# Expert stage of an attention and mixture-of-experts kernel: stationary weights with 448-token blocks in place of 128-token tiles

## The diff under test

The expert stage works on blocks of 448 rows (four groups of 112), at least one block for each expert. Gate and up take 128 hidden units of the weights as stationary operand and 448 tokens as moving columns, so the hidden values come out with hidden units on partitions and go to the down projection without a transpose. Down keeps hidden values stationary, 112 tokens at a time, and 256 output columns moving. The weights of the next expert are split in six pieces of 1024 columns beside the first block of each expert, from one raw buffer whose pieces are reloaded one by one; before there were two. The scaling by the mean weight moves from GpSimd into ScalarE's read of PSUM, GpSimd issues four indirect adds for each block, and the pad rows (448 behind each expert's last row) are written by one DMA for each expert on SyncE's queue, from a constant in DRAM. The experts are unrolled, each with one block loop.

The diff, cut; most removed lines stand in the kernel above and are left out here:

```diff
-TILE = 128
+GRP = 4
+ROWS = 112
+TILE = GRP * ROWS
 MAXT = -(-TOK // TILE)
-REGION = MAXT * TILE + TILE
+REGION = (MAXT + 1) * TILE
 RW = D + 1
 MAXTILES = TOPK * TOK // TILE + E
 NEG = -1e30
-HF = FC // 2
-HALF = FF // 2
-THIRDS = 3
 WT = DC * FF
-WC = 512
-CH = WT // WC
-WCH = THIRDS * CH
-WE = THIRDS * WT
+WC = WT // 2
+WCH = 6
+WE = 3 * WT
...
+    pads = np.zeros((TILE, RW), np.float32)
+    pads[:, D:] = (TOK + np.arange(TILE, dtype=np.int32))[:, None].view(np.float32)
+    return c, rows, pads
...
+        xin = sb("xin", [ROWS, GRP, RW])
+        idnext = sb("idnext", [ROWS, GRP], I32)
+        idnow = sb("idnow", [ROWS, GRP], I32)
         x_hi = sb("x_hi", [P, DC, TILE], F32R)
         x_lo = sb("x_lo", [P, DC, TILE], F32R)
...
+        act = sb("act", [P, 2, TILE])
+        h_sb = sb("h_sb", [P, 2, TILE])
         h_hi = sb("h_hi", [P, FC, TILE], F32R)
         h_lo = sb("h_lo", [P, FC, TILE], F32R)
...
+        y_sb = sb("y_sb", [ROWS, GRP, D])
...
@@ SyncE's program @@
             sp.wait_ge(s_wlo, WCH)
...
+            for k in range(WCH):
+                sp.dma_start(w_raw[:, k * WC:(k + 1) * WC], ffw[1][:, k * WC:(k + 1) * WC]).then_inc(s_raw[k], 16)
             store_x2(NPAIR - 1)
+            def write_tail(e):
+                n = sp.value_load(counti[0:1, e:e + 1], min_val=0, max_val=TOK)
+                row = nc.s_assert_within(n + e * REGION, 0, E * REGION - TILE)
+                sp.dma_start(slots[bass.ds(row, TILE), :].rearrange("(p g) w -> p (g w)", g=GRP),
+                             padrows.rearrange("(p g) w -> p (g w)", g=GRP)).then_inc(s_tails, 16)
+            sp.wait_ge(s_tail, 1)
+            write_tail(0)
             sp.wait_ge(s_first, 1)
...
             for e in range(E):
                 lo = sp.value_load(first[0:1, e:e + 1], min_val=0, max_val=MAXTILES)
                 hi = sp.value_load(first[0:1, e + 1:e + 2], min_val=0, max_val=MAXTILES)
...
+                if e == 0:
+                    for q in s_scat:
+                        sp.wait_ge(q, 16 * TOPK * 2 * (NPAIR // 2))
+                sp.wait_ge(s_tails, 16 * (e + 1))
                 with sp.Fori(lo, hi) as t:
...
+                    sp.wait_ge(s_xt[DC - 1], t + 1)
                     sp.wait_ge(s_id, t + 1)
                     row = nc.s_assert_within(e * REGION + (t - lo) * TILE, 0, E * REGION - TILE)
...
+                    sp.dma_start(xin[:, :, :].rearrange("p g w -> p (g w)"),
+                                 slots[bass.ds(row, TILE), :].rearrange("(p g) w -> p (g w)", g=GRP)
+                                 ).then_inc(s_in, 16)
+                if e + 1 < E:
+                    write_tail(e + 1)
             total = sp.value_load(first[0:1, E:E + 1], min_val=1, max_val=MAXTILES)
...
+            taken = sp.to_reg(total + 1)
+            sp.wait_ge(s_xt[DC - 1], taken)
+            sp.wait_ge(s_id, taken)
+            sp.dma_start(xin[:, :, :].rearrange("p g w -> p (g w)"),
+                         slots[0:TILE, :].rearrange("(p g) w -> p (g w)", g=GRP)).then_inc(s_in, 16)
+            added = sp.to_reg(16 * GRP * total)
             sp.wait_ge(s_pad, 16)
             sp.wait_ge(s_out, 16 * NPAIR)
             sp.wait_ge(s_add, added)
...
@@ TensorE's program @@
             def tile_transpose(t):
                 pe.wait_ge(s_in, 16 * (t + 1))
                 for c in range(DC):
...
+                    for g in range(GRP):
+                        m = pe.transpose(b_xt[c][:, g * ROWS:(g + 1) * ROWS], xin[:, g, c * P:(c + 1) * P],
+                                         ident[0:ROWS, 0:ROWS])
+                    m.then_inc(s_xt[c], 1)
+            def hidden(par, t, f):
+                cols = slice(f * P, (f + 1) * P)
                 for which, banks, done in ((0, b_gate, s_gate), (1, b_up, s_up)):
                     wh, wl = wpart(w_hi[par])[which], wpart(w_lo[par])[which]
...
+                    o = banks[f % 2][:, 0:TILE]
+                    for c in range(DC):
+                        if f == 0 and which == 0:
+                            pe.wait_ge(s_xlo, DC * t + c + 1)
+                        pe.matmul(o, wh[:, c, cols], x_hi[:, c, :], start=(c == 0), stop=False)
+                        pe.matmul(o, wh[:, c, cols], x_lo[:, c, :], start=False, stop=False)
+                        m = pe.matmul(o, wl[:, c, cols], x_hi[:, c, :], start=False, stop=(c == DC - 1))
+                    m.then_inc(done, 1)
+            def project_down(par, t, f):
+                pe.wait_ge(s_hlo, FC * t + f + 1)
+                if f == 0:
+                    pe.wait_ge(s_y, 2 * t + 2)
                 wh, wl = wpart(w_hi[par])[2], wpart(w_lo[par])[2]
...
+                for g in range(GRP):
+                    o = b_y[g // 2][0:ROWS, g % 2 * D:(g % 2 + 1) * D]
                     for k, (left, right) in enumerate(((h_hi, wh), (h_hi, wl), (h_lo, wh))):
...
+                        m = pe.matmul(o, left[:, f, g * ROWS:(g + 1) * ROWS], right[:, f, :],
+                                      start=(f == 0 and k == 0 and g % 2 == 0), stop=(f == FC - 1 and k == 2),
+                                      skip_group_check=True)
+                    if f == FC - 1 and g % 2:
+                        m.then_inc(s_down, 1)
+            def block(t, par):
+                for f in range(FC):
+                    if f >= 2:
+                        pe.wait_ge(s_h, FC * t + f - 1)
+                    if f == FC - 1:
+                        tile_transpose(t + 1)
+                    hidden(par, t, f)
+                    if f >= 3:
+                        project_down(par, t, f - 3)
+                for f in range(FC - 3, FC):
+                    project_down(par, t, f)
             pe.wait_ge(s_first, 1)
             tile_transpose(0)
...
+            for e in range(E):
+                lo, hi, _ = tiles_of(pe, e)
+                pe.wait_ge(s_wlo, WCH * (e + 1))
+                with pe.Fori(lo, hi) as t:
+                    block(t, e % 2)
...
@@ ScalarE's program @@
             def x_high(t):
...
+                for c in range(DC):
+                    a.wait_ge(s_xt[c], t + 1 + c)
+                    nc.scalar.copy(x_hi[:, c, :], b_xt[c][:, 0:TILE]).then_inc(s_xhi, 1)
+            def silu(t, f):
+                a.wait_ge(s_gate, FC * t + f + 1)
+                nc.scalar.activation(act[:, f % 2, :], b_gate[f % 2][:, 0:TILE], ACT.Silu).then_inc(s_act, 1)
+            def hidden_high(t, f):
+                a.wait_ge(s_h, FC * t + f + 1)
+                nc.scalar.copy(h_hi[:, f, :], h_sb[:, f % 2, :]).then_inc(s_hhi, 1)
+            def weights_high(e, par, k):
+                a.wait_ge(s_raw[k], 16 * (e + 1))
+                cols = slice(k * WC, (k + 1) * WC)
+                nc.scalar.copy(w_hi[1 - par][:, cols], w_raw[:, cols]).then_inc(s_whi, 1)
+            def reload(e, k):
+                a.wait_ge(s_wlo, WCH * (e + 1) + k + 1)
+                a.dma_start(w_raw[:, k * WC:(k + 1) * WC],
+                            ffw[e + 2][:, k * WC:(k + 1) * WC]).then_inc(s_raw[k], 16)
+            def take_output(t, e):
+                a.wait_ge(s_idnow, t + 1)
+                a.wait_ge(s_mean, 1)
+                for n in range(GRP // 2):
+                    a.wait_ge(s_down, 2 * t + n + 1)
+                    nc.scalar.activation(y_sb[:, 2 * n:2 * n + 2, :].rearrange("p g d -> p (g d)"),
+                                         b_y[n][0:ROWS, :], ACT.Copy, scale=meanw[0:ROWS, e:e + 1]
+                                         ).then_inc(s_y, 1)
+            def step(t, e, par, split, again):
+                for f in range(FC):
+                    silu(t, f)
+                    hidden_high(t, f)
+                    if split and f < WCH:
+                        weights_high(e, par, f)
+                    if split and again and 1 <= f <= WCH:
+                        reload(e, f - 1)
+                a.wait_ge(s_up, FC * (t + 1))
+                x_high(t + 1)
+                take_output(t, e)
+            def expert(e, par, again):
+                lo, hi, end = tiles_of(a, e)
+                step(lo, e, par, True, again)
+                with a.If(end - lo), a.Fori(lo + 1, hi) as t:
+                    step(t, e, par, False, False)
+            def last_expert(e, par):
+                lo, hi, _ = tiles_of(a, e)
+                with a.Fori(lo, hi) as t:
+                    step(t, e, par, False, False)
             x_high(0)
...
+            for e in range(E - 1):
+                expert(e, e % 2, e + 2 < E)
+            last_expert(E - 1, 1)
...
@@ VectorE's program @@
             def x_low(t):
...
+                for c in range(DC):
+                    v.wait_ge(s_xhi, DC * t + c + 1)
+                    V.tensor_tensor(x_lo[:, c, :], b_xt[c][:, 0:TILE], x_hi[:, c, :], ALU.subtract).then_inc(s_xlo, 1)
+            def take_ids(t):
                 v.wait_ge(s_in, 16 * (t + 1))
...
+                V.tensor_copy(idnext[:, :], xin[:, :, D:RW].rearrange("p g w -> p (g w)").bitcast(I32)
```

(197 more changed lines are left out.)

110 lines of the change are left out of this document (9 added, 101 removed).

## The program it belongs to

```python
def _L0_ffn_ref(x, router_w, gate_w, up_w, down_w):
    ...
    logits = xf @ router_w.T
    probs = jax.nn.softmax(logits, axis=-1)
    topk_p, topk_i = jax.lax.top_k(probs, TOP_K)          # TOP_K = 2
    topk_p = topk_p / topk_p.sum(axis=-1, keepdims=True)
    def body(out, inputs):
        e, gw, uw, dw = inputs
        sel = topk_i == e
        mask = sel.any(axis=-1)
        w_tok = (topk_p * sel).sum(axis=-1)
        cnt = mask.sum().astype(xf.dtype)
        mean_w = jnp.where(cnt > 0, w_tok.sum() / jnp.maximum(cnt, 1.0), 0.0)
        h = jax.nn.silu(xf @ gw.T) * (xf @ uw.T)
        eo = h @ dw.T
        out = out + mask[:, None].astype(xf.dtype) * eo * mean_w
        return (out, None)
    ...
x = x + _L0_xattn_ref(_layernorm(x, axis=-1), ctx_1024, ctx_1024, ...)
x = x + _L0_ffn_ref(_layernorm(x, axis=-1), ...)          # x: (16, 100, 256)
```

## Baseline

| | value |
|---|---|
| time, median of 3 runs | 530.38 us (530.26 to 531.0) |
| the profiled execution: span | 528.9 us |
| PE busy | 476.4 us (90%) |
| DVE busy | 321.5 us (61%) |
| ACT busy | 265.6 us (50%) |
| POOL busy | 186.4 us (35%) |
| from 240 to 520 us: PE, DVE, ACT, POOL busy | 274.7, 148.8, 120.0, 89.4 us of 280 |
| granted TensorE clock from 212 to 224, 224 to 232, 240 to 520 us | 0.50, 0.58, 1.00 |
| tiles of the expert stage (executions of its lines L1245 and L1250) | 30 |
| first gate matmul, last output tile taken from PSUM | 224.7 us, 516.2 us |

### Its profile

The page is one execution under the profiler, slowest core; times in us unless marked ns, Lnnn a source line. Parts: engine busy times, 40 slices in busy tenths (PEclk is TensorE's granted clock), DMA queues, the critical chain, the costliest instruction groups (busy, mean ns, idle before and its releaser), DMA issues. The chain is left out here.

```text
span 528.9 us, 10721 instructions
## 1 busy us (share of the span) xinstructions
PE 476.4 (90%) x2879; PEld 375.3 (71%) x2880; DVE 321.5 (61%) x827; ACT 265.6 (50%) x878; POOL 186.4 (35%) x211
## 2 busy tenths in 40 slices
PE   2999999999999983199999999999999999999980
PEld 2656666665666542078888888888888888888870
DVE  3476988989998656345665456655655555553430
ACT  1287777677777870044544445544444444532320
POOL 5201327355372434712332323323333232232232
PEclk9699999999999995579999999999999999999996
DMA  7166102112020171371531634415317212112110
GB/s 210 33 184 241 32 12 54 32 34 63 7 58 14 50 286 47 96 274 32 168 117 35 215 83 139 147 32 196 101 20 256 42 20 32 27 21 39 20 20 10
DMA packets 21738, 46.26 MB, mean 87 GB/s; under 512 B 5032, under 2 KB 18600, under 8 KB 20684
## 3 DMA queue, kind: packets, MB, share of 16 engines
q10 hardware_dynamic: 1982, 23.29, 11.6%
q1 hardware_dynamic: 12974, 14.34, 9.3%
q0 software_dynamic: 6752, 8.29, 9.2%
HBM read 34.21 MB, written 10.04 MB: 84 GB/s over the span
## 5 line engine op out<-in xcount | busy, mean ns | idle before, releaser
L752 ACT ACTIVATE probs<-b_s,negmax 100x100 f32<-100x100 f32 x256 | 85.6, 358 | 25.2 <-DVE negmax L1005 21.8
L615 PE MATMUL b_s<-w_hi,x_hi 128*128 128x512 f32 x180 | 77.1, 428 | 1.1 <-issue 1.1
L617 PE MATMUL b_s<-w_hi,x_lo 128*128 128x512 f32 x180 | 72.3, 402 | 0.0
L616 PE MATMUL b_s<-w_lo,x_hi 128*128 128x512 f32 x180 | 72.2, 401 | 0.0
L640 PE MATMUL b_pv<-w_hi,h_hi 128*128 128x256 f32 x240 | 69.8, 291 | 1.4 <-DVE h_lo L1102 1.4
L640 PE MATMUL b_pv<-w_hi,h_lo 128*128 128x256 f32 x240 | 67.4, 281 | 0.0
L640 PE MATMUL b_pv<-w_lo,h_hi 128*128 128x256 f32 x240 | 67.3, 280 | 0.0
L1245 POOL TENSOR_SCALAR y_sb<-y_raw,mean 128x256 f32<-128x256 f32 x30 | 32.8, 1093 | 75.9 <-DVE y_raw L1109 75.7
L1250 POOL DMA_INDIRECT out<-y_sb,idnow x30 | 49.1, 1638 | 25.6 <-issue 23.0
L780 ACT CAST h_hi<-b_small 128x512 fp32r<-128x512 f32 x30 | 17.6, 587 | 80.7 <-PE b_small L631 80.7
L1116 DVE TENSOR_TENSOR w_lo<-w_raw,w_hi x84 | 57.3, 682 | 0.0
(11 more groups left out here) (142 smaller groups left out, 1004.1 us busy)
## 6 DMA issues: line engine op xcount, KB each, us to landing
w_raw<-in_ffw ACTq DMA_DIRECT2D x7, 3072.0 KB, 10.1
xin<-slots SPq DMA_DIRECT2D x30, 128.5 KB
w_raw<-in_ffw SPq DMA_DIRECT2D x1, 3072.0 KB, 10.8
kblk<-krot SPq DMA_DIRECT2D x128, 12.5 KB, 1.8
out<-x_all SPq DMA_DIRECT2D x8, 200.0 KB
ctx_all<-in_ctxT SPq DMA_DIRECT2D x1, 1200.0 KB, 6.1
x_all<-in_x SPq DMA_DIRECT2D x1, 1200.0 KB
cst<-in_consts SPq DMA_DIRECT2D x1, 539.0 KB, 7.5
```

The source lines that it names most:

```text
L615: pe.matmul(o, lh, rh, start=(k == 0), stop=False)
L616: pe.matmul(o, lh, rl, start=False, stop=False)
L617: m = pe.matmul(o, ll, rh, start=False, stop=(k == n - 1))
L752: m = nc.scalar.activation(probs[:, N % 3, h, :], b_s[N % 3][0:S, h * S:(h + 1) * S], ACT.Exp, bias=negmax[:, N % 4, h:h + 1], accum_out=p ...
```

## On the chip

Change in run time: -4.4%.

The kernel after took 508.0 us (median of 5 runs, 505.4 to 508.6), against 530.38 us before; the ratio is 0.9562 with a 95% interval of 0.9537 to 0.9587. The profiled execution has a span of 503.6 us, 25.3 us less than the 528.9 us of before.

The account below looks back on a forecast made before the run. The prediction took TensorE to bound the kernel where the change acts, with VectorE and ScalarE waiting for it. It summed 530.4 - 27 + 4 + 2 - 2 to about 507 us, range 498 to 517.

Parts of the forecast that it names:

- The number of blocks: Expert stage: one block each for the six larger experts taken as likeliest, 405 to 448 rows on average; eight blocks in all.
- an expert above 448 rows: Expert stage: one of six experts needs a second block, adding 31.6 us, about 538 us; chance of slower 0.12.
- A block: Expert stage: 96 wide matmuls 19.7 us, 96 down matmuls 11.3 us, eight short transposes 0.6 us, together 31.6 us.
- A tile: Old expert stage: 24 wide matmuls, 24 down matmuls and 10 transposes make 9.35 us per tile, 280 us for 30.
- 27 had been foreseen: Expert stage: 280 us for 30 tiles becomes 253 us for eight blocks, removing 27 us.
- the extra scatters: End of the last block: four scatters of 1.60 us issue instead of one, an estimated 4 us uncovered.
- the bigger first load and the loop entries: First block's bigger load, transposes and casts, and loop entries of eight unrolled experts: estimated at 2 us.
- waits of the weight split: VectorE's split pieces: hidden, except perhaps in the first three steps of a block; 2 us allowed.
- an unsized gain from the earlier pad rows: Pad rows no longer wait behind the scatters on POOL: some time won, no size given.
- the -2: Last term of the forecast sum, 2 us subtracted; the prediction does not say what it stands for.

## Afterwards

### Why the prediction was right, and which terms were off

**The main cause.** The change made the kernel 4.4% faster mainly because TensorE, which had no free time in the expert stage, no longer transposes the hidden values. With 240 transposes put back into the new kernel, as many as the old one had for its hidden values, it took 533.5 us, 1.0043 of the kernel before (1.0026 to 1.0059), instead of 508.0 us: 25 us for 240, and 0.109 us each by the length of a block (35.12 against 31.85 us). This is more than the distance of 0.09 us between transposes in a row, as the wide matmul behind a group of them also held back the next one by 0.085 us. The Trainium skill, TensorE: Matmul & The Clock Gate, Part 4: PE-mode transpose, gives about 275 ns for one in a kernel's context (measured there on bf16). The trace before has the same duration, 272 ns, but with matmuls on both sides only the distance to the next one counted.

**The balance of the stage.** It became 34.9 us shorter, from 291.5 to 256.6 us, and the rows account for it, as an estimate. All transposes with their breaks took 32.8 us before (30 tiles of 9.54 us, less 24 wide matmuls of 0.234 and 24 down matmuls of 0.118 us each) and take 6.7 us after (by the same sum on 8 blocks), 26 us less. The wide matmuls, 720 of 512 columns before and 768 of 448 after, are 11 us less. The down matmuls, 768 instead of 720, are 5.7 us more, as a group of 112 tokens costs as much as one of 128. The two ends of the stage are 3.5 us less.

**The number of blocks.** The prediction took one block for each expert as likeliest, from the tiles per expert and the total of 3,200 rows, and kept 12 in 100 for an expert above 448 rows. The new trace has 32 scatters, four to a block, so there were eight blocks. This step held, but the rows before could not have settled it: four tiles of 128 say only that an expert had 385 to 512 rows.

**A block.** Predicted 31.6 us, measured 31.85. The sum of 96 wide matmuls scaled by columns (0.205 us, measured 0.205) and 96 down matmuls at 0.118 us (measured 0.118) held. That only the wide ones go with the padded rows was tried on its own: with blocks of 480 rows, 3,840 in all as in the old kernel, a block took 33.08 us and the kernel 518.5 us, 0.9755 of before (0.9728 to 0.9782). So 448 instead of 480 rows is worth 10 us, but with the old number of padded rows the change would still gain 12 to 13 us.

**A tile, mis-sized.** The prediction had 9.35 us for a tile, from distances within rows of equal matmuls. The output was taken every 9.54 us. The missing 0.19 us lie mostly in the breaks: the first wide matmul behind each of the two groups of hidden transposes was followed 0.08 to 0.09 us later than the others. The prediction's row of 11 wide matmuls began one behind it, so the break was left out. The timeline of the kernel before, behind four transposes:

```profile
307.77 0.48 PE L615 MATMUL b_s<-w_hi,x_hi 128*128 128x512 f32 x1
308.08 0.39 PE L616 MATMUL b_s<-w_lo,x_hi 128*128 128x512 f32 x1
308.31 0.39 PE L617 MATMUL b_s<-w_hi,x_lo 128*128 128x512 f32 x1
```

The first distance is 0.31 us, the second 0.23. Over 30 tiles 0.19 us make 5.7 us more to gain; the eight longer blocks take 2 us of it back. Besides, the old stage had 5.3 us beyond its 30 tiles (291.5 - 286.2), the new one 1.8 us beyond its 8 blocks. In the old one TensorE was idle for 0.8 us in the first tile, waiting for VectorE's `h_sb`, and for 1.4 us in the last, waiting for `h_lo`. Its first 12 wide matmuls came 0.427 us apart, against 0.234 later, about 2.3 us in all, and the first eight of the new one 0.373 against 0.205, about 1.3 us. The granted clock over these matmuls was 0.50 in both kernels (1.2 GHz), behind a stretch in which TensorE was mostly idle (busy for 1.3 of 12 us in the old, 2.3 of 12 us in the new one). In all the stage gained 34.9 us where 27 had been foreseen.

**The attention stage, missed.** The prediction said nothing of it, and it cost 6.8 us. The change also doubled the pieces in which GpSimd splits the first expert's weights, beside the attention: 1024 columns instead of 512. VectorE's normalisation `xn` is two instructions for each pair of sequences, of 0.41 us each where GpSimd does nothing beside them. In five pairs the first starts 0.07 us after GpSimd's cast of a piece, and the second ends 0.15 us after GpSimd's subtraction that makes the low part, whatever their own work. With pieces of 512 columns the two take 2.03 us, with 1024 columns 3.55 us; `xn` is in the chain of waits of the new kernel, and each of these pairs goes from 22.9 to 24.4 us. Two runs show it from both sides: the new kernel with only the small pieces put back took 500.8 us, 0.9422 of before (0.9392 to 0.9452), and the old kernel with only the large pieces took 539.6 us, 1.0141 (1.0106 to 1.0176). The Trainium skill, SBUF — State Buffer, Who interferes with whom, says that VectorE in a 2-port mode (a `tensor_scalar` from SBUF to SBUF can be one) and GpSimd hold a shared port pair for a whole instruction while the other "fully blocks". The trace agrees with it in the ends: 110.85 us behind 110.70 before, and 114.36 us behind 114.21 after. That it is this port pair which makes `xn` wait was not tried on its own; the runs show that the size of GpSimd's pieces sets the length of `xn`.

**The ends.** For the extra scatters 4 us were foreseen, 2.8 us came: 12.7 to 15.5 us from the last read of PSUM to the end. The four scatters of the last block start 1.77 us apart, but the first starts 0.9 us behind the last read of PSUM instead of 2.4, as GpSimd no longer scales the output. From the counts to the first gate matmul the distance stayed 13.7 us: the load of the first block of rows was issued 7.7 instead of 10.2 us behind the counts, but took 3.6 instead of 1.7 us until TensorE started on it, and the transposes and casts 2.4 instead of 1.8 us. No wait of the weight split was seen on TensorE, where 2 us were allowed.

**The sum.** The prediction names 4 us for the scatters, 2 us for the bigger first load and the loop entries, 2 us for waits of the weight split, and an unsized gain from the earlier pad rows, but it adds up +4 + 2 - 2. If the -2 is that gain, one term of 2 us is left out, and its terms give 509 us instead of 507. The measured 508.0 us lies beside both.

That the time came out so near was partly luck, by misses of opposite sign: against the sum as it was made (27 us less for the stage, 4 more for the rest), the stage gained 8 us more, the end lost 1 us less, and the attention stage lost 6.8 us that no term held.

### What to carry to other kernels

Where TensorE has no free time, choose which operand is stationary so that a product comes out in the layout that the next matmul needs, and price a transpose with its break (0.109 us here) and not by the distance within a row (0.09 us). Count the matmuls that do not get cheaper with fewer rows: here 48 more down matmuls took back 5.7 us. Take the length of a tile from the distance between two executions of a once-per-tile line, and use sums of single instructions only for what changes. When a diff also changes the size of pieces that GpSimd works on beside VectorE's critical instructions, read that stage too: here a longer GpSimd instruction made a `tensor_scalar` of VectorE longer.

### What the hardware showed

A VectorE `tensor_scalar` of 100x256 float32 values took 0.41 us with GpSimd idle, and 2.50 to 2.57 us beside a GpSimd subtraction of 1024 columns, which itself took 2.35 us. So a change on an engine that was busy for 35% of the span cost 6.8 us. VectorE's `tensor_reduce` of PSUM values (`negmax`) in the same stage took 0.565 us on average in both kernels.

A wide matmul behind a group of four transposes was followed by the next one after 0.29 instead of 0.205 us, so in these rows a group of transposes cost 0.085 us on top of its number of transposes.
